# A four-layer graph network: four-deep tiles in the last node stage, carried rows written whole beside the basis loads, rows ahead of weights, and source keys turned from whole records

**Trace summary.** How to read it: one execution, slowest core, us unless ns; L and a number is a source line. 1 busy time by engine, 2 the same in 40 slices (tenths; PEclk the granted TensorE clock), 3 DMA queues, 4 the chain that set the end, 5 groups by cost and what they waited for, 6 DMA issues and landing times. The chain is left out here.

```text
span 4589.8 us, 64176 instructions
## 1 busy us (share of the span) xinstructions
PE 3590.0 (78%) x17336; PEld 2832.9 (62%) x17336; DVE 2785.4 (61%) x7597; ACT 1672.0 (36%) x3980; POOL 1991.9 (43%) x1837
## 2 busy tenths in 40 slices
PE   4959988878883899995999958999223547699985
PEld 3846666567752788884888846777111345578864
DVE  6767766577763676764666635887454345555553
ACT  1526433367772221210101104555342033355553
POOL 0523644477560555542444427774675534300000
PEclk6969999977797999997999979999555677899995
DMA  2824544466533222212111127664454666500019
GB/s 77 289 51 129 141 127 128 125 181 185 146 87 115 58 68 65 66 59 63 33 37 37 37 53 233 221 225 133 151 165 154 219 174 180 163 0 0 0 51 286
DMA packets 425784, 541.07 MB, mean 118 GB/s; under 512 B 72747, under 2 KB 367606, under 8 KB 425468
## 3 DMA queue, kind: packets, MB, share of 16 engines
q1 hardware_dynamic: 346077, 323.32, 21.9%
q0 software_dynamic: 79520, 215.56, 17.5%
HBM read 322.97 MB, written 215.73 MB: 117 GB/s over the span
## 5 line engine op out<-in xcount | busy, mean ns | idle before, releaser
L1648 DVE SCALAR_TENSOR_TENSOR l2e_M<-psum,coef,l2e_M 128x256 f32<-128x256 f32 x1332 | 581.1, 479 | 286.4 <-PE psum L1550 261.3
L1550 PE MATMUL psum<-l2e_Bhigh,l2e_gThigh 128*128 128x512 f32 x1480 | 581.3, 393 | 8.5 <-DVE l2e_M L1648 8.5
L1550 PE MATMUL psum<-l2e_Blow,l2e_gThigh 128*128 128x512 f32 x1480 | 578.1, 391 | 0.0
L1550 PE MATMUL psum<-l2e_Bhigh,l2e_gTlow 128*128 128x512 f32 x1480 | 577.5, 390 | 0.0
L1582 ACT ACTIVATE l2e_gThigh<-psum 128x512 fp32r<-128x512 f32 x74 | 44.2, 598 | 895.5 <-PE psum L1526 895.5
L1506 POOL TENSOR_TENSOR l2e_Mlow<-l2e_M,l2e_Mhigh 128x512 fp32r<-128x512 f32 x74 | 95.5, 1290 | 536.7 <-ACT l2e_Mhigh L1599 536.7
L967 PE MATMUL psum<-l_W,l_aggT 128*128 128x256 f32 x1184 | 324.6, 397 | 0.0
L1550 PEld LDWEIGHTS psum<-l2e_Bhigh,l2e_gThigh 128*128 128x128 f32 x1480 | 278.9, 188 | 67.1 <-DVE l2e_M L1648 11.1
L1550 PEld LDWEIGHTS psum<-l2e_Bhigh,l2e_gTlow 128*128 128x128 f32 x1480 | 278.5, 188 | 58.5
L1550 PEld LDWEIGHTS psum<-l2e_Blow,l2e_gThigh 128*128 128x128 f32 x1480 | 278.8, 188 | 55.7
L834 POOL DMA_INDIRECT l_G<-sums,sorted_rec x222 | 231.5, 1043 | 150.5 <-PE psum L954 103.3
(11 more groups left out here) (448 smaller groups left out, 9286.0 us busy)
## 6 DMA issues: line engine op xcount, KB each, us to landing
sums<-R SPq DMA_DIRECT2D x148, 256.0 KB
node_sums<-zero SPq DMA_DIRECT2D x1, 18944.0 KB
dense_sums<-zero SPq DMA_DIRECT2D x1, 18944.0 KB
na_X<-in_x SPq DMA_DIRECT2D x37, 512.0 KB, 5.2
x<-na_X SPq DMA_DIRECT2D x37, 512.0 KB, 3.6
node_sums<-l2e_res SPq DMA_DIRECT2D x74, 256.0 KB, 2.1
nd_X<-x SPq DMA_DIRECT2D x37, 512.0 KB, 3.6
x<-nd_X SPq DMA_DIRECT2D x37, 512.0 KB, 3.3
```

What stands on the lines that cost most here:

```text
L1550: ins = nc.tensor.matmul(C.bank[1 + (i + 2 * par) % 4][:, :], gT[x][:, par, 2 * j + h, :], B[y][:, h, 2 * p:2 * p + 2, :].rearrange("p b d ...
L1648: ins = nc.vector.scalar_tensor_tensor(out=out, in0=bank, scalar=c, in1=out, op0=ALU.mult, op1=ALU.add)
```

**Old kernel.**

| | before |
|---|---|
| time, median of 3 | 4591.83 us |
| the profiled execution's own time / its span | 4591.46 / 4589.8 us |
| busy: PE, PEld, DVE, ACT, POOL | 3590.0, 2832.9, 2785.4, 1672.0, 1991.9 us |
| bias and map blocks ahead of the first node stage | from 913.03, first row load of the stage at 923.47 |
| carry, loads, splits ahead of relational layer 1 | 1449.46 to the first gather at 1486.19 |
| the same ahead of relational layer 2 | 2114.74 to 2149.90 |
| weight block of the middle node stage | 2727.96 to 2733.53 |
| end of the last carry to the first row load of the last node stage | 3672.14 to 3686.75 |
| Gram loop of the last node stage | 3687 to 4011 |

**Reference program.**

```python
h = relu(layernorm(x)); x = x + L0(h)   # 4 x: x + relu(segment_sum((LN(x) @ conv_w[i])[src] * w, dst) + b); then @ post_w + post_b
h = relu(layernorm(x)); x = x + L1(h)   # W pruned by column norms of h; messages w * (h @ W.T)[src], small ones dropped
                                        # unless locked; segment_sum over dst, + b
h = relu(layernorm(x)); x = x + L2(h)   # twice: sum over 10 bases of coef[type, b] * (h[src] @ basis[b]) * decay,
                                        # segment_sum over dst, + bias + h @ loop_w, relu; then + h, layernorm * g + b
h = relu(layernorm(x)); x = x + L3(h)
# L3: e = relu(h[src] + h[dst] + attr); n = segment_sum(e, src) + segment_sum(e, dst) + (1 + eps) * h
#     relu(batchnorm(n @ W1)); relu(batchnorm(. @ W2))       W1 is 256 x 512, W2 512 x 256
```

**Modification.**

- `nodes_l3`: the tiles of x and the gathered sums become four deep (the dense sums stay two deep, read two steps later in the queue), and the building of a step comes one step later. The splits of both weights, and the load of the second, move from ahead of the loop into the small block behind it, to ScalarE and GpSimd.
- `carry_over`: it reads the first row of each chunk too, adds the carried sum to it on VectorE, and writes the rows with no addition in the DMA. For the relational layer it also splits the basis rows (high on ScalarE, low on VectorE). One half of the basis and the loop weights are loaded during the stage ahead, the other half beside the carry.
- `nodes_l0`, `nodes_l2`: the weights are loaded within the stage's block, behind the first rows of x; the biases of later layers are loaded at the end of `nodes_l0`; the row maps are made at the end of `l0_layers`.
- Source keys: not read element by element into 128 partitions at the start of `nodes_l2`, but as whole 8-word records, one chunk to a partition, at the start of `l3_edges`, cast and transposed by TensorE.

```diff
--- before.py
+++ after.py
-def carry_over(nc, C, tag, k, table, bias, flat=None, fix=None):
+def carry_over(nc, C, tag, k, table, bias, flat=None, fix=None, split=(), raw=(), late=None):
+
 
 
     with ExitStack() as ctx:
         m = Mem(nc, ctx)
-        tail = m.sb(f"{tag}_tail", [P, D])
-        more = m.sb(f"{tag}_more", [P, D])
-        read, plain, summed, copied, zero = (m.sem(f"{tag}_{x}") for x in ("tail_read", "tail_plain", "carry_summed", "carry_copied", "zrow_put"))
-        added = C.mem.sem(f"{tag}_carry_added")
+        tail, head, more = (m.sb(f"{tag}_{x}", [P, D]) for x in ("tail", "head", "more"))
+        read, plain, summed, copied, zero, rounded, cut = (m.sem(f"{tag}_{x}") for x in (
+            "tail_read", "tail_plain", "carry_summed", "carry_copied", "zrow_put", "rounded", "cut"))
+        put = C.mem.sem(f"{tag}_carry_put")
+        ends = table[0:EP, :].rearrange("(c p) d -> p c d", p=P)
         with nc.Block() as block:
             @block.sync
             def _(sp):
-                sp.dma_start(tail[0:NC, :], table[0:EP, :].rearrange("(c p) d -> p c d", p=P)[P - 1]).then_inc(read, 16)
+                sp.dma_start(tail[0:NC, :], ends[P - 1]).then_inc(read, 16)
+                sp.dma_start(head[0:NC, :], ends[0]).then_inc(read, 16)
                 sp.dma_start(table[ZROW:ZROW + 1, :], bias[0:1, :]).then_inc(zero, 16)
+                if late:
+                    late(sp)
                 sp.wait_ge(zero, 16)
 
             @block.vector
             def _(dve):
-                dve.wait_ge(read, 16)
+                dve.wait_ge(read, 32)
                 nc.vector.tensor_tensor(tail[0:NC, :], tail[0:NC, :], bias[0:NC, :], ALU.subtract).then_inc(plain, 1)
                 dve.wait_ge(summed, 1)
-                nc.vector.tensor_copy(more[0:NC, :], C.bank[0][0:NC, 0:D]).then_inc(copied, 1)
+                nc.vector.tensor_tensor(more[0:NC, :], C.bank[0][0:NC, 0:D], head[0:NC, :], ALU.add).then_inc(copied, 1)
+                for i, (whole, high, low) in enumerate(split):
+                    dve.wait_ge(rounded, i + 1)
+                    nc.vector.tensor_tensor(low, whole, high, ALU.subtract).then_inc(cut, 1)
+
+            @block.scalar
+            def _(act):
+                for (whole, high, low), here in zip(split, raw):
+                    act.wait_ge(*here)
+                    nc.scalar.activation(high, whole, ACT.Copy).then_inc(rounded, 1)
 
             @block.tensor
             def _(pe):
@@ -670,8 +684,8 @@
                 pool.wait_ge(copied, 1)
                 nc.gpsimd.indirect_dma_start(out=table if flat is None else flat,
                                              out_offset=bass.IndirectOffsetOnAxis(ap=(C.fix_row[k] if fix is None else fix)[0:NC, :], axis=0),
-                                             in_=more[0:NC, :], in_offset=None, compute_op=ALU.add).then_inc(added, 16)
-                pool.wait_ge(added, 16)
+                                             in_=more[0:NC, :], in_offset=None).then_inc(put, 16)
+                pool.wait_ge(put, 16)
...
+        mapped = m.sem("l0_maps_made")
+        mapf, fixf = m.sb("l0_mapf", [P, NC]), m.sb("l0_fixf", [P, 1])
...
+                nc.vector.tensor_copy(mapf[:, :], C.rec[:, :, R_MAPS]).then_inc(mapped, 1)
+                nc.vector.tensor_copy(fixf[0:NC, :], C.fix_row[0][0:NC, :]).then_inc(mapped, 1)
+                dve.wait_ge(mapped, 2)
+                for k in range(3):
+                    if k < 2:
+                        nc.vector.tensor_scalar(C.map3[k][:, :], mapf[:, :], 3.0, float(k), ALU.mult, ALU.add).then_inc(mapped, 1)
+                    nc.vector.tensor_scalar(C.fix3[k][0:NC, :], fixf[0:NC, :], 3.0, float(k), ALU.mult, ALU.add).then_inc(mapped, 1)
...
-def nodes_l0(nc, C, A, total, x1):
+def nodes_l0(nc, C, A, total, x1, biases):
 
     n = NODE_STEPS
     with ExitStack() as ctx:
         m = Mem(nc, ctx)
         W, b = m.sb("na_W", [P, 2, D]), m.sb("na_b", [P, D])
-        load_all(nc, C, "na", [(W[:, :, :], A["l0_pw"].rearrange("(h p) d -> p h d", p=P)), (b[:, :], A["l0_pb"].broadcast_to([P, D]))])
+        ready, blank, later = m.sem("na_weights"), m.sem("na_zero_row"), m.sem("na_biases")
...
+                    if first(s, 1):
+                        sp.dma_start(b[:, :], A["l0_pb"].broadcast_to([P, D])).then_inc(ready, 16)
+                        sp.dma_start(W[:, :, :], A["l0_pw"].rearrange("(h p) d -> p h d", p=P)).then_inc(ready, 16)
                 run_steps(sp, n, [(0, load), (4, lambda s, r: keep_x.put(sp, s, r, summed, x1, X1[:, r % 2, :, :]))], 4)
+                for j, name in enumerate(("l1_b", "l2_bias1", "l2_bias2")):
+                    sp.dma_start(biases[:, j, :], A[name].broadcast_to([P, D])).then_inc(later, 16)
                 keep_x.finish(sp)
+                sp.wait_ge(later, 48)
...
-        B = [m.sb(f"{tag}_B{part}", [P, 2, NB, D], F32R) for part in ("high", "low")]
-        L = [m.sb(f"{tag}_L{part}", [P, 2, D], F32R) for part in ("high", "low")] if head else None
-        with ExitStack() as load:
-            raw = Mem(nc, load).sb(f"{tag}_raw", [P, 2, NB, D])
-            rawL = Mem(nc, load).sb(f"{tag}_rawL", [P, 2, D])
-            load_all(nc, C, tag, [(raw[:, h, :, :], A[f"l2_basis{layer}"][:, h * P:(h + 1) * P, :].rearrange("b p d -> p b d")) for h in range(2)] +
-                     ([(rawL[:, :, :], A["l2_lw1"].rearrange("(h p) d -> p h d", p=P))] if head else []))
-            split_in_two(nc, Mem(nc, load), f"{tag}_B", [(raw[:, h, :, :], B[0][:, h, :, :], B[1][:, h, :, :]) for h in range(2)] +
-                         ([(rawL[:, :, :], L[0][:, :, :], L[1][:, :, :])] if head else []))
...
-        load_all(nc, C, "nd", [(W1[:, :, :], A["l2_lw1"].rearrange("(h p) d -> p h d", p=P)),
-                               (W2[:, :, :], A["l2_lw2"].rearrange("(h p) d -> p h d", p=P)),
-                               (g[:, :], A["l2_g"].broadcast_to([P, D])), (b[:, :], A["l2_b"].broadcast_to([P, D]))])
+        ready = m.sem("nd_weights")
...
-                for keys, row in ((C.skey, 0), (C.nkey, 1)):
-                    sp.dma_start(keys[:, :], rec_s[row:EP + row, R_SRC].rearrange("(c p) -> p c", p=P),
-                                 allow_slow_non_contiguous=True).then_inc(C.keyed, 16)
-
                 def load(s, r):
                     if s >= 2:
                         sp.wait_ge(joined, s - 1)
                     sp.dma_start(X1[:, s % 2, :, :], rows(x1, s, KT)).then_inc(xread[s % 2], 16)
+                    if s == 1:
+                        for tile, name in ((b, "l2_b"), (g, "l2_g")):
+                            sp.dma_start(tile[:, :], A[name].broadcast_to([P, D])).then_inc(ready, 16)
+                        for tile, name in ((W1, "l2_lw1"), (W2, "l2_lw2")):
+                            sp.dma_start(tile[:, :, :], A[name].rearrange("(h p) d -> p h d", p=P)).then_inc(ready, 16)
...
+        here, following = (m.sb(f"l3_{x}", [P, P, REC], I32) for x in ("recs_here", "recs_following"))
+        line = m.sb("l3_key_lines", [P, 2, P])
+        keyed, lined = m.sem("l3_src_recs"), m.sem("l3_keys_turned")
...
-                dve.wait_ge(C.keyed, 32)
-                link(nc.vector.tensor_copy(C.src_keys[:, :], C.skey[:, :]))
+                dve.wait_ge(keyed, 32)
+                link(nc.vector.tensor_copy(line[0:NC, 0, :], here[0:NC, :, R_SRC]))
+                link(nc.vector.tensor_copy(line[0:NC, 1, :], following[0:NC, :, R_SRC]))
+                dve.wait_ge(lined, 1)
+                link(nc.vector.tensor_copy(C.src_keys[:, :], C.bank[4][:, 0:NC]))
...
-                pe.wait_ge(sorted_by_src, 3)
+                pe.wait_ge(sorted_by_src, 2)
+                nc.tensor.transpose(C.bank[4][:, 0:NC], line[0:NC, 0, :], C.ident[0:NC, 0:NC])
+                nc.tensor.transpose(C.bank[5][:, 0:NC], line[0:NC, 1, :], C.ident[0:NC, 0:NC]).then_inc(lined, 1)
+                pe.wait_ge(sorted_by_src, 5)
...
+                for tile, row in ((here, 0), (following, 1)):
+                    sp.dma_start(tile[0:NC, :, :], rec_s[row:EP + row, :].rearrange("(c p) k -> c p k", p=P)).then_inc(keyed, 16)
...
-        W1p, W2p = ([m.sb(f"ne_{w}{part}", [P, k, k2], F32R) for part in ("high", "low")] for w, k, k2 in (("W1", 2, 2 * D), ("W2", 4, D)))
-        with ExitStack() as load:
-            W2 = Mem(nc, load).sb("ne_W2", [P, 4, D])
-            load_all(nc, C, "ne_second", [(W2[:, :, :], A["l3_w2"].rearrange("(h p) d -> p h d", p=P))])
-            split_in_two(nc, Mem(nc, load), "ne_W2", [(W2[:, :, :], W2p[0][:, :, :], W2p[1][:, :, :])])
...
-            split_in_two(nc, m, "ne_W1", [(W1[:, :, :], W1p[0][:, :, :], W1p[1][:, :, :])])
             tiles = inner.enter_context(ExitStack())
             mt = Mem(nc, tiles)
-            X3, S = mt.sb("ne_X3", [P, 2, KT, D]), mt.sb("ne_S", [P, 2, KT, D])
-            Gd = mt.sb("ne_Gd", [P, 2, KT, D])
+            X3, S = mt.sb("ne_X3", [P, 4, KT, D]), mt.sb("ne_S", [P, 2, KT, D])
```

(132 more changed lines are left out.)

22 lines of the change are left out of this document (11 added, 11 removed).

**Forecast.** The prediction took the two-deep ring to bound the last node stage, and lone loads and splits the gaps: 65 + 21 + 19 + 9 + 10 + 5 + 16 + 5 - 4 = 146 us, 4591.8 to about 4446 us, range 4415 to 4480.

**Effect.** Faster: a run takes 3.1% less time than it did.

The changed kernel took 4448.76 us (median of 4 runs, 4444.65 to 4453.37) and the kernel before, on the same chip, 4593.18 us (4588.98 to 4595.95): a ratio of 0.9687, interval 0.967 to 0.9703, or 144 us less. The prediction was 4446 us with a range of 4415 to 4480. The profiled execution has a span of 4448.5 us, 141.3 us less than the 4589.8 us of before. The kernels of the later sections were timed in two other series, in which the kernel before took 4582.8 us (the four kernels on the last node stage) and 4585.0 us (the two on keys and carry), so kernels of different series are compared by their ratios to the kernel before.

A forecast was written before the change was run, and what follows sets the result against it.

The forecast's parts named there:

- the ring of two buffers: Last node stage: a load and four gathers start only when the step two back is built, setting the 8.5 us step.
- the step falls to 6.7 us, 65 us in all: Last node stage, four deep: step estimated at 6.7 us, 1.8 us less in each of 36 steps, 65 us.
- The next limit: Last node stage, four deep: TensorE's 5.9 us a step, or the transfers' 5.6 us at full share, not quite reached.
- the carry needs about 15 us: Gaps before the relational layers, 36.7 and 35 us: basis loads and splits fit beside the carry, so 21 and 19 us go.
- The blocks ahead of the first node stage: Bias and map blocks ahead of the first node stage: 10 us saved.
- The load and splits ahead of the last one: Last node stage: the lone load of the second weights and both splits ahead of the loop, 9 us saved.
- The weights of the middle one: Middle node stage drops its weight block: 5 us saved.
- Rows written whole: Carries: writing the carried rows whole saves perhaps 5 us over five carries.
- keys read as whole records win 16 us: Middle node stage: first join, waiting 14.71 us for x behind element-wise key reads, starts about 16 us earlier in its stage.
- a small part of 4 us at the edge stage: Cost of key records read and turned at the edge stage's start; 4 us together with basis rows fetched beside gathers.
- Basis rows fetched beside running gathers: Cost of fetching basis rows beside running gathers; 4 us together with the key records at the edge stage.
- The strongest way to the other side: Last node stage: outstanding transfers slow each other, step 13 us, giving back 160 us, about 4610 us; chance of slower 0.02.

**Why the weight layers behind the loop run faster.**

The code of the two weight layers is the same before and after, TensorE is busy without a gap and the granted clock is 1.00 in both, yet a matmul takes 395 ns before and 389 after. From one start to the next, in 12 us of each timeline, there are 0.2334 and 0.2267 us. The window view of 100 us and the group view of TensorE in 200 us (line, operation, count, busy us, mean ns, idle before), kernel before and then kernel after:

```profile
4100.00:4200.00 100.00, 100.00 (x431) 80.32 (x429) 57.48 (x81) 55.82 (x81) 0.00 (x0) 1.00 0.00 0
...
L2257 PE MATMUL psum<-nf_Xhigh,ne_W1high 128*128 128x512 f32 x143 | 56.5, 395 | 0.0
```

```profile
3969.00:4069.00 100.00, 100.00 (x443) 82.81 (x442) 58.76 (x84) 58.34 (x85) 0.00 (x0) 1.00 0.00 0
...
L2323 PE MATMUL psum<-nf_Xhigh,ne_W1high 128*128 128x512 f32 x146 | 56.8, 389 | 0.0
```

The change moved the high and low parts of both weights in SBUF, from ahead of the 148 KB tile ne_T to behind it.

### The two-deep loop, with the parts in their old place

```diff
+        W1p, W2p = ([m.sb(f"ne_{w}{part}", [P, k, k2], F32R) for part in ("high", "low")] for w, k, k2 in (("W1", 2, 2 * D), ("W2", 4, D)))
         W1 = m.sb("ne_W1", [P, 2, 2 * D])
...
-            split = Mem(nc, ctx)
-            W1p, W2p = ([split.sb(f"ne_{w}{part}", [P, k, k2], F32R) for part in ("high", "low")] for w, k, k2 in (("W1", 2, 2 * D), ("W2", 4, D)))
```

> As the kernel with the whole two deep loop, but the high and low parts of both weights lie in SBUF where they lay before the change, ahead of the big tile; they are still made behind the loop. Nothing else differs. Theory (their place sets the pace at which TensorE takes matmuls at full clock, 0.2334 us before the change and 0.2267 us after it): pace 0.2334 us again, the end of the kernel about 10 us longer than with the parts behind the tile, about 4521 us. Rival (the pace comes from something else, such as where the instructions lie or what ran earlier): pace stays 0.2267 us and the time is that of the two deep kernel.

Measured: 4520.96 us, ratio 0.9867 (0.985 to 0.9883), against 4506.73 us (0.9812 to 0.9845) in the same series of the kernel with the parts behind. The group view of TensorE, with the parts behind the tile and then ahead of it, and the casts of x, one a step:

```profile
L2319 PE MATMUL psum<-nf_Xhigh,ne_W1high 128*128 128x512 f32 x38 | 14.8, 389 | 0.0
...
L2340 ACT ACTIVATE nf_Xhigh<-ne_T x37: 1056/1061/1062, 3960.7 to 4349.8; 128x1024 fp32r x32, 128x1024 fp32r<-128x1024 f32 x5
```

```profile
L2318 PE MATMUL psum<-nf_Xhigh,ne_W1high 128*128 128x512 f32 x38 | 15.0, 395 | 0.0
...
L2339 ACT ACTIVATE nf_Xhigh<-ne_T x37: 1056/1060/1060, 3947.0 to 4347.2; 128x1024 fp32r x32, 128x1024 fp32r<-128x1024 f32 x5
```

From the first to the last cast of x there are 389.1 us (3960.7 to 4349.8) with the parts behind and 400.2 us (3947.0 to 4347.2) ahead. The other traces fall in the same two groups: 388.9 to 389.4 us in the five other kernels with the parts behind, 400.3 us in the kernel before. The whole spans of the two profiled executions are nearly equal, 4513.9 and 4514.5 us, as the stages ahead, whose code is the same, took 13.7 us longer in the first; the medians of four executions each are 14.2 us apart. The place of the parts is the cause of this stage's gain. Moving the 16 KB of parts also moves ne_W1, the big tile and the loop's tiles by 16 KB; of these TensorE reads none in the two weight layers. The order of allocation leaves the moving operands (nf_X, nf_R) in their place. Which of the parts' addresses matters, and by what path, wasn't tried.

**What the keys and the carry are worth.**

### The source keys read element by element again

```diff
+                for keys, row in ((C.skey, 0), (C.nkey, 1)):
+                    sp.dma_start(keys[:, :], rec_s[row:EP + row, R_SRC].rearrange("(c p) -> p c", p=P),
+                                 allow_slow_non_contiguous=True).then_inc(C.keyed, 16)
...
-                dve.wait_ge(keyed, 32)
-                link(nc.vector.tensor_copy(line[0:NC, 0, :], here[0:NC, :, R_SRC]))
-                link(nc.vector.tensor_copy(line[0:NC, 1, :], following[0:NC, :, R_SRC]))
-                dve.wait_ge(lined, 1)
-                link(nc.vector.tensor_copy(C.src_keys[:, :], C.bank[4][:, 0:NC]))
+                dve.wait_ge(C.keyed, 32)
+                link(nc.vector.tensor_copy(C.src_keys[:, :], C.skey[:, :]))
```

> The changed kernel with the source keys read as before the change: element by element at the start of the middle node stage, no whole records, no turning by TensorE. Theory from the two traces (the wait only moved): the middle node stage loses about 11 us, since its rows of x wait behind the element-wise reads, and the edge stage wins about 10 us, since VectorE no longer stands still 23.9 us for the records at its start; the kernel is within 5 us of the changed one, 4444 to 4454 us. Rival (the prediction's: 16 us won by the new reading, about 2 us given back): the kernel is 14 us slower than the changed one, about 4463 us.

Measured: 4445.53 us, ratio 0.9696 (0.9683 to 0.971), not to be told from the changed kernel's 0.9687 (0.967 to 0.9703). The timeline of this kernel: the wait of the first join is back, and the edge stage starts without one.

```profile
2675.11 0.39 SPq L1750 DMA_DIRECT2D skey<-rec_s  x1
...
2699.86 2.33 POOL L1785 TENSOR_TENSOR nd_X<-nd_X,nd_G 128x1024 f32<-128x1024 f32 x1 [14.40 <-DMA nd_X<-x]
...
3164.76 0.20 DVE L1941 CAST src_keys<-skey 128x74 f32<-128x74 int32 x1 [3.40 <-PEq L1746]
```

From the start of the middle node stage to the last carry there are 3596.45 - 2675.11 = 921.3 us here, and 3598.65 - 2674.61 = 924.0 us in the changed kernel. The new way of reading keys moved a wait of some 10 us from one stage to the next and won nothing. The four loads of 256 KB (l_attr) that start the edge stage also tell what the whole records cost there: they land in 19.4 us (median) beside the records and in 3.8 us here, with the same gathers beside them. The gathers alone don't make these loads late; the record reads do. Whether their shape (74 rows of 4 KB) or their place among the gathers makes them slow wasn't tried.

```profile
l_attr<-attr_d SPq DMA_DIRECT2D x4, 256.0 KB, 19.4
```

### The carried rows added by the DMA again

```diff
-                sp.dma_start(head[0:NC, :], ends[0]).then_inc(read, 16)
...
-                dve.wait_ge(read, 32)
+                dve.wait_ge(read, 16)
...
-                nc.vector.tensor_tensor(more[0:NC, :], C.bank[0][0:NC, 0:D], head[0:NC, :], ALU.add).then_inc(copied, 1)
+                nc.vector.tensor_copy(more[0:NC, :], C.bank[0][0:NC, 0:D]).then_inc(copied, 1)
...
-                                             in_=more[0:NC, :], in_offset=None).then_inc(put, 16)
+                                             in_=more[0:NC, :], in_offset=None, compute_op=ALU.add).then_inc(put, 16)
```

> The changed kernel with every carry as before the change: the first rows of the chunks aren't read, and the DMA adds the carried rows to them; the basis rows are still loaded and split beside it. Theory (the gain of both relational gaps comes from loading and splitting beside the carry): from the carry's tail read to the first gather stays 16 to 19 us instead of the 36.7 and 35.2 of before, each of the five carries moves by less than 2 us, and the kernel is at 4445 to 4458 us. Rival (writing the rows whole is what shortened the gaps): the gaps grow by 5 us or more each and the kernel takes 4475 us or more.

Measured: 4452.58 us, ratio 0.9711 (0.9698 to 0.9724); the interval of this kernel and that of the changed one (0.967 to 0.9703) overlap. The timeline of this kernel, for the gap ahead of relational layer 1:

```profile
1432.20 0.28 SPq L654 DMA_DIRECT2D l_tail<-node_sums  x1
...
1450.46 0.98 POOL L1509 DMA_INDIRECT l2e_G<-node_sums,map  x1 [6.75 <-POOLq L651]
```

18.3 us against 17.3, and 17.9 against 17.7 for layer 2; the third and the last carry take 14.9 and 14.4 us against 13.6 and 13.0. So the traces give 3.9 us for these four carries, about 1 us each, which the times of the whole kernels can't tell from nothing. With this excluded, the change leaves only the loading and splitting beside the carry as what shrank the two relational gaps; a kernel with these loads and splits put back behind the carry wasn't run.

**Why the prediction of 4446 us came out right, and which of its steps did not.**

The measured time was 4448.8 us, 144 us less than before, and 146 had been forecast. The main cause is the loop of the last node stage that sums and normalises rows and builds the Gram matrix. With its old two-deep form put back alone, the ratio to the kernel before was 0.9829 and not 0.9687, which is 65 us; in the traces the loop itself took 318.6 us and not 263.4, which is 55. The second cause is the basis rows of the relational layers, loaded and split beside the carry: the two gaps went from 36.7 and 35.2 us to 17.3 and 17.7, together 36.9 us. That the total came within 3 us was partly luck: one term of 16 us failed, and gains that nobody had foreseen filled its place.

- **The claim that no engine is full in the last node stage, and that the ring of two buffers sets the step of 8.5 us.** Right for the rows of x, wrong for the gathers. The prediction held that a load and four gathers, both started when the step two back is built, make the step. With the rows of x alone put back to that wait the kernel took 4543.8 us (0.9918 of the kernel before), and with the gathers alone put back 4443.4 us (0.97), no different from the changed kernel. In the old order VectorE has to see the rows of x before it builds the step before them, and only then is the next load issued; the gathers of a step have two steps to land. The waits say so: 133.2 us for x in 300 us of the old loop, and none for the gathers (rows at the end of this section).
- **The claim that the step falls to 6.7 us, 65 us in all.** About right in size. Measured from build to build the step fell from 8.44 to 6.60 us, 66 us in 36 steps; the first build came 1.4 us later behind the first load and the end 2.5 us later behind the last build, and 62.4 us remained. Some 7 us of them weren't the buffers: with the old loop in the otherwise changed kernel the loop took 318.6 us, not the 325.8 of before, for a cause that stays open. The next limit is the one foreseen, the DMA engines: their share was 0.66 before and is 0.84 now, and rows of x that landed in 3.6 us now land in 10.5 (median). The Trainium skill, page "Trainium Kernel Development and Optimization", section "Key Constraints", says that DMAs of all issuing queues share the same 16 engines and interleave. The traces agree: with the gathers, which another queue issues, put back to two steps, the rows of x landed in 6.7 us and not 10.5.
- **The claim that the carry needs about 15 us and that loads and splits fit beside it, 21 and 19 us.** Measured 19.4 and 17.5.
- **The smaller terms.** The blocks ahead of the first node stage, forecast at 10 us, gave 11.6. The load and splits ahead of the last one, 9 us, gave 10.4 with a carry in it. The weights of the middle one, 5 us, gave 6.8 with a carry in it. Rows written whole, 5 us over five carries, gave 3.9 us over the four that were measured; with the addition by the DMA put back alone the kernel took 4452.6 us (0.9711), which overlaps the changed kernel.
- **The claim that keys read as whole records win 16 us, for a small part of 4 us at the edge stage.** This step failed. The middle node stage won 10.8 us, and the edge stages lost 10.5: VectorE stood 23.9 us idle there for two reads of 296 KB that landed 20 us after they were issued, with 16 gathers and four loads beside them. With the old reading put back alone the kernel took 4445.5 us (0.9696), the same time. The wait had moved. What was right is that the element-wise reads delay the rows of x. There are 51895 packets under 512 bytes in the changed kernel and 70867 with the old reading put back, 18972 more. The Trainium skill, page "DMA: Bandwidth & Descriptors", section "Rules for kernel authors", states that a last dimension that isn't contiguous becomes one descriptor for each element. The two reads had 2 x 9472 = 18944 elements, and the traces agree with it within 28 packets.
- **Basis rows fetched beside running gathers, a small cost.** Relational layer 1 took 3.1 us longer in the changed kernel. No run parts this from other causes.
- **Not foreseen: 10.6 us in the two weight layers, whose code is the same.** The change put the high and low parts of the weights behind the big tile in SBUF. In the kernel with the two-deep loop put back, moving them ahead of it again made 4521.0 us of 4506.7, and 400.2 us of 389.1 in this stage. Without this gain the kernel would have taken about 4459 us, 13 us more than forecast.
- **Not foreseen and left open: 6.6 us in the first node stage.** Its length in kernels that share its code varied from 328.7 to 336.6 us, while it took 339.1 us before.

The strongest way to the other side was that many outstanding transfers slow each other until the step takes 13 us. They did slow each other (landing 3.6 to 10.5 us), but the depth hid it. Its price was summed wrong: a step of 13 us instead of 8.5 costs 162 us, and set against the other terms, 81 us, it gives 4673 us and not 4610.

The waits of VectorE in 300 us of the old loop and in 220 us of the new one (us in total, times, longest), where the claim on x and gathers can be read:

```profile
DVE ne_n_st L447 <- DMA ne_X<-x: 133.2, 35, 4.4
```

```profile
DVE ne_n_st L447 <- DMA ne_X<-x: 34.2, 13, 4.8
DVE ne_S L2195 <- DMA ne_S<-dense_sums: 15.9, 10, 4.3
```

**What to carry to other kernels.**

When a loop has several rings of the same depth, follow one engine around the loop and find the load whose wait lies in the closed chain; deepen that one and see which load the engine waits for next, since depth on the others is only memory. Measure a step by the work and not by its loads, as deep buffers let the loads run ahead. When a slow read is moved out of one stage, look where its consumer stands in the next: here it was the first thing that VectorE needed, it landed after 20 us, and the gain was gone. When only tiles are moved, compare the matmul pace at full clock before and after: a few nanoseconds each were some 11 us here.

**What the runs showed of the hardware.**

The pace of back-to-back float32r matmuls of 128x512 at the full granted clock (1.00, 2.4 GHz) depended on where the stationary operands (here the parts of the weights) lie in SBUF: 0.2267 us from one to the next with them behind the big tile, 0.2334 ahead of it, 2.9% apart. Two kernels whose code differs only in where these operands are allocated show it, with matmul records of 389 and 395 ns and stages of 389.1 and 400.2 us. The Trainium skill, page "TensorE: Matmul & The Clock Gate", section "Wait — 56ns, not 53.3ns?", gives 215.7 ns for 512 columns once the clock is full; neither place reached that here.

Two DMA reads of 296 KB, issued first but with 16 indirect gathers of 128 rows and four loads of 256 KB beside them, landed after 20 us. The 256 KB loads landed in 3.0 us at the start of the same stage before the change, where the records weren't read, in 19.4 us (medians) after it, and in 3.8 us with the record reads alone taken out again.
